# Turning the last quarter of the attention rows on TensorE instead of VectorE and DMA

## The diff under test

Only the second step changes. VectorE turns the second half's first 1024 columns (`turn_part`) and no longer all 2048. TensorE turns the last eight 128 x 128 blocks into `psP`, at the start of its body, and ScalarE copies them to the last quarter of `AT`, after the second search pass of tile `b + 1` and ahead of the exponential of tile `b + 2`. The store and load of the second half move half as much, through a tensor `t_h` of their own. VectorE waits for the eight transposes before it writes the fourth chunk of new logits over that `E` buffer.

```diff
@@ -60,6 +60,8 @@
     W = D + 1
     HALF = N // 2
     CH = NT // 2
+    TURNED = CH // 2
+    TAIL = HALF + TURNED * P
     ZR = 8
     assert D == 256 and A == 64 and NT == 32 and NLC == 4
 
@@ -76,6 +78,8 @@
         q_s = scratch("q_s", (STEPS, NT, P, 2, P))
         k_s = scratch("k_s", (NT, P, P))
         v_s = scratch("v_s", (NT, P, D))
+
+        t_h = scratch("t_h", (2, P // 4, 4, TURNED // 2, 4, 64))
         z_s = scratch("z_s", (NT, P, D))
         x1_s = scratch("x1_s", (NT, P, D))
         y0_s = scratch("y0_s", (NT, P, D))
@@ -196,6 +200,8 @@
         thr_ready = sem("thr_ready")
         flag_ready = sem("flag_ready")
         turned = sem("turned")
+        tail_psum = sem("tail_psum")
+        tail_ready = sem("tail_ready")
         al_ready = sem("al_ready")
         attn_read = sem("attn_read")
         adj_used = sem("adj_used")
@@ -370,9 +376,12 @@
                 if G >= 2:
 
                     sp.wait_ge(at_in[h][G % 2], 64 * (G // 2))
+                part = h == 1 and G >= NT
+                dst = t_h[G % 2] if part else t_s[G % 2, h]
+                end = TAIL if part else (h + 1) * HALF
                 for b in range(4):
-                    sp.dma_start(t_s[G % 2, h, :, :, :, b, :].rearrange("c a j x -> c (a j) x"),
-                                 M[32 * b:32 * b + 32, h * HALF:(h + 1) * HALF].rearrange("c (j x) -> c j x", x=64)
+                    sp.dma_start(dst[:, :, :, b, :].rearrange("c a j x -> c (a j) x"),
+                                 M[32 * b:32 * b + 32, h * HALF:end].rearrange("c (j x) -> c j x", x=64)
                                  ).then_inc(m_stored[h], 16)
 
             def load_turned(G, h):
@@ -381,9 +390,12 @@
                 if G > 0:
 
                     sp.wait_ge(attn_read, 2 * (G - 1) + h + 1)
+                part = h == 1 and G >= NT
+                src = t_h[G % 2] if part else t_s[G % 2, h]
+                end = TAIL if part else (h + 1) * HALF
                 for a in range(4):
-                    sp.dma_start(AT[32 * a:32 * a + 32, h * HALF:(h + 1) * HALF],
-                                 t_s[G % 2, h, :, a].rearrange("c j b x -> c (j b x)")).then_inc(at_in[h][G % 2], 16)
+                    sp.dma_start(AT[32 * a:32 * a + 32, h * HALF:end],
+                                 src[:, a].rearrange("c j b x -> c (j b x)")).then_inc(at_in[h][G % 2], 16)
 
             def body(n, b):
                 G = n * NT + b
@@ -648,6 +660,24 @@
 
             lhs = AT[:, :].rearrange("p (h i m j) -> p h i j m", h=2, i=CH // 2, j=2)
 
+            lhs_part = AT[:, HALF:TAIL].rearrange("p (i m j) -> p i j m", i=TURNED // 2, j=2)
+
+
+            def turn_tail(t):
+
+                G = NT + t
+                if t == 0:
+                    pe.wait_ge(v_ready, NT)
+                    pe.wait_ge(kq_ready, NT)
+                    pe.wait_ge(z_ready, NT)
+                else:
+                    pe.wait_ge(tail_ready, t)
+                pe.wait_ge(turned, 2 * G + 1)
+                for i in range(CH - TURNED):
+                    last = nc.tensor.transpose(psP_all[:, i * P:(i + 1) * P],
+                                               E[G % 3][:, TAIL + i * P:TAIL + (i + 1) * P], ident[:])
+                last.then_inc(tail_psum, 1)
+
             def attention(n, t, h):
 
                 G = n * NT + t
@@ -661,7 +691,12 @@
                         pe.wait_ge(h_done, t)
                 for j in range(CH):
                     jt = h * CH + j
-                    last = nc.tensor.matmul(psA[:, 0:D], lhs[:, h, j // 2, j % 2], XA[:, jt, 0:D],
+                    w = lhs[:, h, j // 2, j % 2]
+                    if n == 1 and h == 1:
+                        if j == TURNED:
+                            pe.wait_ge(tail_ready, t + 1)
+                        w = lhs_part[:, j // 2, j % 2] if j < TURNED else AT[:, jt * P:(jt + 1) * P]
+                    last = nc.tensor.matmul(psA[:, 0:D], w, XA[:, jt, 0:D],
                                             start=(jt == 0), stop=(jt == NT - 1))
                 last.then_inc(attn_read, 1)
 
@@ -704,6 +739,8 @@
             def body(n, b):
                 j = first_piece[n, b]
                 a = places(n, b)
+                if n == 1 and tile(b - 1):
+                    turn_tail(b - 1)
                 if tile(b + 2):
                     logits(n, b + 2, 2)
                     logits(n, b + 2, 3)
@@ -803,6 +840,11 @@
                     powers(n, b, LAST)
                 if tile(b + 1):
                     sign_sum(n, b + 1, MID)
+                if n == 1 and tile(b - 1):
+
+                    act.wait_ge(tail_psum, b)
+                    act.wait_ge(attn_read, 2 * (G - 1))
+                    nc.scalar.copy(AT[:, TAIL:N], psP_all).then_inc(tail_ready, 1)
                 if tile(b + 2):
                     q = (G + 2) % 4
                     act.wait_ge(rowmax_ready, G + 3)
@@ -1128,6 +1170,13 @@
 
             turned_to = M[:, :].rearrange("p (h a i r j) -> p h i j a r", h=2, a=4, i=CH // 2, j=2)
 
+            part_to = M[:, HALF:TAIL].rearrange("p (a i r j) -> p i j a r", a=4, i=TURNED // 2, j=2)
+
+            def turn_part(G):
+
+                V.transpose(part_to, E[G % 3][:, HALF:TAIL].rearrange(
+                    "p (i j a r) -> p i j a r", i=TURNED // 2, j=2, a=4)).then_inc(turned, 1)
+
             def turn(G, h):
 
                 V.transpose(turned_to[:, h], E[G % 3][:, h * HALF:(h + 1) * HALF].rearrange(
@@ -1176,7 +1225,10 @@
                 if tile(b + 2):
                     take_logits(n, b + 2, 1)
                 if tile(b - 1):
-                    turn(G - 1, 1)
+                    if n == 0:
+                        turn(G - 1, 1)
+                    else:
+                        turn_part(G - 1)
                     V.scalar_tensor_tensor(al0, kept[0][(G - 1) % 4], kept[1][(G - 1) % 4], floor[(G - 1) % 4],
                                            ALU.add, ALU.max)
                 fence()
@@ -1185,6 +1237,8 @@
                 if out:
                     V.bn_aggr(mv[:, 0, :], stats[:])
                 if tile(b + 2):
+                    if n == 1 and tile(b - 1):
+                        v.wait_ge(tail_psum, b)
                     take_logits(n, b + 2, 3)
                 fence()
                 if out:
```

## What the kernel has to compute

```python
R = S + eye(N); R = R / R.sum(-1, keepdims=True)          # S is adj
for n in range(2):
    q = Xa @ W1.T @ W2.T;  k = Xa @ W3.T
    probs = softmax(q @ k.T)                                # 4096 x 4096
    # keep the largest entries of each row up to a mass of 0.9, set the rest to 0
    keep_sorted = cs - sp < 0.9
    A = probs * mask;  A = A / maximum(A.sum(-1, keepdims=True), 1e-12)
    Xf = R @ Xf
    Xa = A @ Xa
    Z = Z + Xf @ U1[n].T + Xa @ U2[n].T
out = x + layernorm(X + Z) * ln_g + ln_b
```

## Baseline

| | |
|---|---|
| median of 3 runs | 2598.58 us |
| profiled execution | 2604.01 us, span 2602.2 us |
| PE, DVE, ACT, POOL busy | 2294.8, 2167.1, 1813.8, 1283.1 us |
| 1900 to 2300 us (inside the second step): PE, DVE, ACT, POOL busy | 366.20, 366.97, 304.02, 260.71 us of 400 |
| DMA share and granted TensorE clock there | 0.71, 0.98 |
| one transpose of a 128 x 128 block on TensorE (L676, first step), median | 272 ns |
| PE idle before L621 for DVE's take of the logits (L1144), 1500 to 2400 us | 71.6 us in 34 waits, the longest 30.2 |
| PE idle before L664 for AT, 1500 to 2400 us | 28.2 us in 22 waits |
| first transposes (L1133) of four tiles in the second step start at | 2053.83, 2088.09, 2123.61, 2159.20 us |

### Profiler output for the unedited kernel

The page is one execution under the profiler, slowest core; times in us unless marked ns, Lnnn a source line. Parts: engine busy times, 40 slices in busy tenths (PEclk is TensorE's granted clock), DMA queues, the critical chain, the costliest instruction groups (busy, mean ns, idle before and its releaser), DMA issues.

```text
span 2602.2 us, 37206 instructions
## 1 busy us (share of the span) xinstructions
PE 2294.8 (88%) x10052; PEld 1919.7 (74%) x10052; DVE 2167.1 (83%) x5244; ACT 1813.8 (70%) x1265; POOL 1283.1 (49%) x3080
## 2 busy tenths in 40 slices
PE   6879999999999999999976999979599799999835
PEld 3458888888888888887765887867487688777734
DVE  6498889888888988898516999899899899998973
ACT  3687778877788878786038777767478677777630
POOL 0134445444454454454004566746466566666552
PEclk9989999999999999999987999989799899999977
DMA  4247777877778777777783777767477677777645
GB/s 157 73 128 185 199 202 190 220 190 193 189 202 221 202 198 199 203 198 209 189 271 103 197 198 194 198 166 198 106 200 193 173 190 199 195 194 188 170 100 118
DMA packets 710703, 474.82 MB, mean 182 GB/s; under 512 B 556256, under 2 KB 627488, under 8 KB 693984
## 3 DMA queue, kind: packets, MB, share of 16 engines
q1 hardware_dynamic: 710368, 471.43, 67.8%
HBM read 305.63 MB, written 165.68 MB: 181 GB/s over the span
## 4 chain that ended last, share of the span: by engine, by line
issue 46%; POOLq 37%; POOL 14%; DVE 2%; DMA 1%; DVEq 1%; SPq 0%; PE 0%
POOLq L492 37%; POOL thr L529 5%; POOL frac L510 3%; POOL walk L503 1%; POOL frac L505 1%; POOL x_t L555 1%; POOL y_t L558 1%; POOL thr L533 1%; POOL walk L520 1%; POOL floor L501 1%; DMA t_s<-M 0%; DVEq L837 0%; POOL frac L502 0%; DVE cand L935 0%; DVE M L926 0%
## 5 line engine op out<-in xcount | busy, mean ns | idle before, releaser
L664 PE MATMUL psA<-XA,AT 128*128 128x256 f32 x4096 | 930.0, 386 | 121.8 <-DMA AT<-t_s 121.6
L664 PEld LDWEIGHTS psA<-XA,AT 128*128 128x128 f32 x4096 | 809.0, 199 | 229.0 <-DMA AT<-t_s 144.3
L645 PE MATMUL psR<-XB,adj 128*128 128x257 f32 (+1 forms) x4096 | 915.8, 381 | 3.3 <-DMA adj<-adj_dram 3.3
L645 PEld LDWEIGHTS psR<-XB,adj 128*128 128x128 f32 x4096 | 780.9, 191 | 120.9 <-DMA adj<-adj_dram 4.0
L764 ACT ACTIVATE sink<-E,thr 128x4096 uint8<-128x4096 f32 x192 | 712.7, 3712 | 201.2 <-DVE thr L911 99.2
L771 ACT ACTIVATE sink<-E,thr 128x4096 uint8<-128x4096 f32 x192 | 712.7, 3712 | 15.1 <-issue 0.4
L1144 DVE TENSOR_SCALAR_CACHE_REDUCE E<-psL 128x1024 f32<-128x1024 f32 x256 | 306.6, 1218 | 93.1 <-PE psL L622 83.0
L935 DVE MAX8 cand<-M 128x8 f32<-128x256 f32 x1040 | 352.3, 413 | 4.8
L516 POOL TENSOR_TENSOR walk<-power 128x2 f32<-128x2 f32 x192 | 127.7, 665 | 444.9 <-ACT power L779 444.9
L621 PE MATMUL psL<-K,qt 128*128 128x512 f32 x512 | 231.9, 453 | 129.7 <-DVE E L1144 107.1
L926 DVE SCALAR_TENSOR_TENSOR M<-E,thr 128x2048 f32<-128x2048 f32 x130 | 306.0, 2354 | 46.3 <-POOL thr L533 36.7
(11 more groups left out here) (175 smaller groups left out, 2096.5 us busy)
## 6 DMA issues: line engine op xcount, KB each, us to landing
adj<-adj_dram SPq DMA_DIRECT2D x512, 256.0 KB, 5.8
t_s<-M SPq DMA_DIRECT2D x512, 256.0 KB, 4.4
AT<-t_s SPq DMA_DIRECT2D x512, 256.0 KB, 5.0
qt<-q_s SPq DMA_DIRECT2D x64, 128.0 KB, 6.3
XB<-x_dram SPq DMA_DIRECT2D x4, 1024.0 KB, 10.0
zf<-x_s SPq DMA_DIRECT2D x32, 128.0 KB, 6.6
y_s<-y_t SPq DMA_DIRECT2D x32, 128.0 KB, 6.4
z_s<-z_t SPq DMA_DIRECT2D x32, 128.0 KB, 3.2
```

The costliest lines, as they stand in the source:

```text
L645: last = nc.tensor.matmul(psR[:, 0:w], adj[:, j % RING, k * P:(k + 1) * P], XB[:, jt, 0:w], start=False, stop=(jt == NT - 1))
L664: last = nc.tensor.matmul(psA[:, 0:D], lhs[:, h, j // 2, j % 2], XA[:, jt, 0:D], start=(jt == 0), stop=(jt == NT - 1))
```

## Timing with the edit

New time over old: 1.0072, so slower.

| | before | after |
|---|---|---|
| median, runs | 2599.49 us, 5 | 2620.26 us, 5 (2612.91 to 2621.39) |
| ratio, 95% interval | | 1.0072, 1.0057 to 1.0088 |
| profiled execution, span | 2604.01, 2602.2 us | 2620.26, 2618.5 us |
| DVE busy over the span | 2167.1 us | 2153.4 us |
| ACT busy | 1813.8 us | 1839.4 us |

The kernel is 0.7% slower. All the work went where the change sent it: less on VectorE and DMA, more on TensorE and ScalarE. The added time lies in the second step, whose tiles run in the slower of two rhythms far more often. The lines that answer to those of before are from a slow tile. This is the timeline of the kernel after, DVE and ACT, 2093 to 2130 us.

What follows compares the result with a forecast made beforehand. VectorE, and almost as closely its ring with ScalarE and GpSimd, was taken to bound the second step. 36 us instead of about 34.9 in some 26 tiles gave near +28 us; slightly less was taken: 2620 us, range 2572 to 2662.

Steps and rivals of the forecast that it cites:

- the slower of two rhythms: Second step: tiles about 35.5 us long, ScalarE waiting 6.64 us for GpSimd under VectorE's masking, against 34.28 us otherwise.
- The other side: Second step: about 26 tiles stay at the quicker pace, each wins 0.9 us, about 2576 us; chance of faster 0.28.
- good rhythm: Second step: 34.28 us between tiles' first transposes; the exponential waits 0.76 us for VectorE's row maximum.
- the saving is worth nothing in a slow tile: VectorE's second transpose, 2.31 us to an estimated 1.16, gains nothing where GpSimd is caught under masking.
- TensorE has room: Eight transposes on TensorE, an estimated 1.1 to 2.2 us, fall in its gaps and cost little.
- what turns the rhythm: Exponential's end to masking shrinks by about 1.2 us, so GpSimd is caught under masking in nearly every tile.
- the longer slow tile: ScalarE's copy lengthens tiles where GpSimd is caught: 0.2 to 0.4 us, up to 1.5 us more with several operations left.
- the win in the good rhythm: Copy eats the exponential's 0.76 us wait, VectorE's pick-up follows at once; about 0.9 us won a tile.
- a ring: Second step: VectorE, nearly always at work, runs with ScalarE and GpSimd in a loop setting tile time almost as closely.

## Review

### Why the time came out as predicted, and where the reasoning missed

**The main cause.** The change puts a copy of 0.99 us on ScalarE right ahead of the exponential of the second step. That copy alone, added to the unchanged kernel, gave a ratio of 1.0079, as much as the whole change (1.0072); the whole change with the copy moved behind the exponential gave 0.9944. The copy costs because it tips a close race. From the exponential on, VectorE works towards the masking of one tile, and GpSimd towards the last fraction that ScalarE's next small exponential needs. Where that fraction starts 0.16 us or more ahead of the masking, it takes 0.19 us. Where it starts 0.04 to 0.18 us behind, it is held until both masking passes are over, up to 4.62 us (in six tiles it is the operation ahead of it); ScalarE waits up to 7.5 us for it, and the tile takes about 36.3 us instead of 34.5. 18 of 31 tiles are so after the change and 6 before. Tile by tile, the 12 newly slow ones are 22.7 us longer, the six that are slow in both kernels 5.3 us longer and the other 13 are 6.9 us shorter, which makes 21.1 us beside the measured 20.8. With VectorE made to wait at the masking for GpSimd's last fraction, which costs VectorE 3.2 us in 900, no tile is slow and the same change is at 0.9937.

**The forecast of slower, 2620 us, held:** 2620.26 us. The chance given to slower was 0.64. The other side was named with its time: good rhythm kept, 2576 us, 22.6 us below the kernel before. With the copy moved behind the exponential, or with VectorE made to wait for GpSimd, that is what happened in kind, but only 13.2 and 14.7 us below the kernel before that each was compared with.

**Right: the saving is worth nothing in a slow tile.** The second transpose went from 2.31 to 1.24 us, and VectorE's wait for GpSimd's threshold in such a tile from 0.56 to 1.64 us: 1.07 saved, 1.08 waited. VectorE's pass that waits for the threshold starts 11.55 us after the tile's first transpose in both.

**Right: TensorE has room.** The eight transposes were priced at 1.1 to 2.2 us and said to cost little. They took 1.06 to 1.94 us, and with one of the eight left the ratio was 1.0099, no better than the whole change.

**Wrong: what turns the rhythm.** The prediction let the time from the end of the exponential to the masking shrink by 1.2 us, the larger part because VectorE's shorter transpose brings it to the exponential's result sooner, and had GpSimd caught in nearly every tile. That time was 15.1 us in the quickest good tiles before and is 14.8 us in most slow tiles after, 0.3 us less and not 1.2: VectorE takes up the result 0.13 us after the exponential's end instead of 1.52, but has lost most of that lead again by the masking. The halved transpose does not make tiles slow by itself: with the copy moved behind the exponential 6 tiles are slow, as before. The copy does it, with VectorE's work untouched: 14 slow tiles. And in the whole change it is 18 of 31 tiles, not nearly all. The prediction also took being caught for the mark of the slow rhythm. GpSimd is held for 4.2 us and more in most good tiles too; what counts is whether it is the fraction that ScalarE needs or the operation behind it.

**Why the copy keeps tiles slow.** In the kernel before, a slow tile had room at the exponential (VectorE took up its result 0.9 to 1.1 us after its end), and after one or two slow tiles the next was good. With the copy the exponential starts at 12.94 us after the first transpose instead of 12.05, VectorE takes the result up 0.13 us after its end, and a slow tile is mostly followed by another, with the copy alone nine in a row from 2087 to 2378 us. In one tile compared in both kernels the masking came 14.87 us after the exponential's end before and 14.79 us with the copy alone, and GpSimd's last fraction 14.71 and 14.83 us after it: of the 0.20 us by which their order turned, 0.12 are GpSimd's. In the traces VectorE's first long pass behind the exponential started 0.92 us after its end and no longer 1.64, and held up another of GpSimd's operations; that GpSimd's 0.12 us come from there is likely, but was not tried by itself. Runs of slow tiles often end at tiles with extra selection work on VectorE (five of the 31, over 43 us long), which give GpSimd time.

**Mis-sized: the longer slow tile.** It was priced at 0.2 to 0.4 us more, and up to 1.5 us where several operations of GpSimd are left. The six tiles that are slow in both kernels are 0.35 to 1.2 us longer. Between the tiles at 2088.09 before and 2093.49 after it is 36.14 - 35.52 = 0.62 us, and only 0.17 us of that is the later exponential (VectorE takes up its result 16.61 and 16.78 us after the tile's first transpose). The rest comes after it, where VectorE's small operations run beside GpSimd's 256-column ones: its scan of 41 elements starts 0.18 us into one of them instead of 0.60, and takes 0.66 us and not 0.25. Where more than the last fraction was left, ScalarE's small exponential came only 0.37 to 0.45 us later.

**Mis-sized: the win in the good rhythm.** 0.9 us a tile was expected with the copy in place. In the change the good tiles that do not follow a long one take 34.2 to 34.5 us (leaving out the first two of the step), against 34.3 to 35.0 us before, a few tenths less at most. VectorE takes up the exponential's result 14.9 to 15.3 us after the first transpose and not 16.0, but 0.7 to 1.0 us of that is lost again before the masking, much of it where VectorE's small operations now run beside GpSimd's 256-column ones. With the copy moved, the good tiles mostly take 33.6 to 33.9 us, and most of the win is there. That the sum came out near 2620 us is partly luck: it was made of 26 tiles of 1.1 us each, where the runs have 12 newly slow tiles of 1.9 us, six of 0.9 us and 13 that became shorter.

### What to carry to other kernels

An engine that looks 24% idle, as ScalarE here from 1900 to 2300 us, can be part of a ring. Before work is moved to it, ask at which of its waits the work lands: 1 us ahead of the operation that the others wait for cost 20 us in all, and the same 1 us in a wait for a result of VectorE cost nothing that showed (2580.85 us, against 2579.58 with the copy cut to 8 columns). Where small operations of GpSimd run close ahead of long two-input operations of VectorE, look at which starts first, tile by tile; a wait of at most 0.5 us on VectorE took the change from a ratio of 1.0072 to 0.9937, an estimated 35 us. And when a wait is added, see in the trace that it holds something: the first one tried here named a tile whose fractions had long been ready, and held nothing.

### What was not expected of the hardware

- GpSimd operations of 0.2 us stretch to 4.6 us when two VectorE masking passes of 2.33 us run back to back: in these tiles GpSimd was not let in between the passes. With VectorE made to wait for GpSimd's last fraction, two operations at 2106.35 and 2108.55 us, both under the masking, took 2.03 and 2.20 us, so there one did get through between the passes. What decides that was not tried.
- It works the other way too. Beside GpSimd's 256-column operations of 0.73 us, VectorE's scan of 41 elements took 0.66 us where it started 0.18 us into one of them, and 0.25 us where it started 0.60 us into it: it ended about 0.1 us after the operation that had begun ahead of it, or at its usual length.
- The effects of single parts do not add. The copy alone is +0.79%, the change without most of the copy -0.50%, together +0.29%; the whole change is +0.72%. In the tiles that the copy makes slow, the shorter transpose is worth nothing.
